# Routed gate and up weights in rows of 32 KB: one indexed transfer a quarter in a mixture-of-experts layer

**Profiler page.** One profiled execution on the slowest core, in us unless ns is written; L12 is line 12 of the kernel. 1 busy time (PEld: TensorE's weight loads), 2 busy tenths in 40 slices (PEclk: granted clock), 3 DMA queues, 4 the chain that ended last, 5 costly groups with the idle time before them and its releaser, 6 DMA issues.

```text
span 2504.9 us, 37693 instructions; the slowest of 8 cores (2438.5 to 2504.9 us)
## 1 busy us (share of the span) xinstructions
PE 2290.5 (91%) x13390; PEld 1144.5 (46%) x13390; DVE 851.3 (34%) x2114; ACT 736.0 (29%) x1410; POOL 531.7 (21%) x572
## 2 busy tenths in 40 slices
PE   4889999999999789999899989989979997999996
PEld 2445545545554434444444444444434443444443
DVE  3436667667678844374111011001101110111110
ACT  4544444444444411202222212211212121212221
POOL 0000000000000000111133342333423342334410
PEclk9999999999999889999999999999989998999998
DMA  8997888877789688849996999998899889979997
GB/s 202 196 134 104 114 124 107 117 122 108 110 126 138 151 178 172 182 81 157 223 200 124 205 181 215 187 204 205 153 205 208 191 150 206 206 166 161 216 206 173
DMA packets 97586, 413.74 MB, mean 165 GB/s; under 512 B 30464, under 2 KB 30720, under 8 KB 63616
## 3 DMA queue, kind: packets, MB, share of 16 engines
q0 software_dynamic: 91216, 373.56, 82.9%
q1 hardware_dynamic: 6192, 37.78, 4.9%
HBM read 824.48 MB, written 142.61 MB: 386 GB/s over the span
## 4 chain that ended last, share of the span: by engine, by line
PE 70%; DMA 19%; DVE 4%; issue 3%; ACT 1%; another core or an unknown queue 1%; POOL 1%; DVEq 0%; ACTq 0%; POOLq 0%; SPq 0%
PE psA L1063 23%; PE psD L1098 13%; PE psP L496 9%; PE psP L487 8%; DMA xg<-xln,tokx 5%; DMA ring<-wgu,iGU 5%; PE psW L352 4%; DMA wvb<-wv 4%; PE psP L478 3%; DMA wdr<-wdb,iD 3%; PE psPV L538 2%; PE psPT L527 2%; PE psS L513 2%; PE psT L1086 1%; DMA out<-yb 1%
## 5 line engine op out<-in xcount | busy, mean ns | idle before, releaser
L1063 PE MATMUL psA<-ring,XT 128*128 128x512 bf16 x3840 | 851.9, 382 | 9.6 <-DMA ring<-wgu,iGU 9.2
L1063 PEld LDWEIGHTS psA<-ring,XT 128*128 128x128 bf16 x3840 | 375.5, 98 | 457.0 <-issue 23.5
L1098 PE MATMUL psD<-wdr,hb 128*128 128x512 bf16 x1920 | 437.6, 388 | 41.2 <-ACT hb L1179 23.4
L1098 PEld LDWEIGHTS psD<-wdr,hb 128*128 128x128 bf16 x1920 | 188.2, 100 | 269.9 <-issue 64.2
L975 POOL DMA_INDIRECT ring<-wgu,iGU x206 | 205.4, 997 | 482.0 <-PE psA L1063 386.6
L1479 DVE COPY XT<-psT 128x1024 bf16<-128x1024 bf16 x104 | 67.6, 685 | 688.0 <-PE psT L1086 685.6
L496 PE MATMUL psP<-wvb,ln1T 128*128 128x512 bf16 x1024 | 243.5, 393 | 32.6 <-DMA wvb<-wv 32.6
L728 ACT ACTIVATE psb<-psS,st_at 128x512 bf16<-128x512 f32 (+1 forms) x320 | 205.2, 643 | 229.7 <-DVE st_at L593 225.3
L1473 DVE TENSOR_TENSOR hb<-psA,hb 128x512 bf16<-128x512 f32 x120 | 82.4, 690 | 486.0 <-PE psA L1063 467.9
L1173 ACT ACTIVATE hb<-psA,cst 128x512 bf16<-128x512 f32 x120 | 82.5, 687 | 537.4 <-PE psA L1063 530.2
L487 PE MATMUL psP<-ln1T,wkb 128*128 128x512 bf16 x1024 | 235.7, 384 | 0.0
(11 more groups left out here) (192 smaller groups left out, 1714.9 us busy)
## 6 DMA issues: line engine op xcount, KB each, us to landing
wdb<-wd POOLq DMA_DIRECT2D x64, 1024.0 KB, 23.8
xsl<-xkv SPq DMA_DIRECT2D x16, 1024.0 KB, 14.2
wvb<-wv POOLq DMA_DIRECT2D x4, 2048.0 KB, 21.7
wkb<-wk POOLq DMA_DIRECT2D x16, 512.0 KB, 7.6
wqb<-wq POOLq DMA_DIRECT2D x16, 512.0 KB, 16.9
x_res<-xkv SPq DMA_DIRECT2D x8, 1024.0 KB, 26.6
out<-x_res SPq DMA_DIRECT2D x8, 1024.0 KB, 8.3
ring<-sgu POOLq DMA_DIRECT2D x16, 512.0 KB
```

The costliest lines, as they stand in the source:

```text
L1063: mm = pe.matmul(psA[k % 4][:], XT[:, J % 8, ct, :], ring[q % NQ][:, ct, :], start=(ct == 0), stop=(ct == NCT - 1))
L1098: mm = pe.matmul(psD[d % 2][:], hb[J % 8][:, ic * 128:(ic + 1) * 128], wdr[co][:, ic, :], start=(ic == 0), stop=(ic == 7))
```

**Starting point.**

| what | value |
|---|---|
| median of 3 runs | 2512.15 us (2509.03 to 2548.41) |
| profiled execution | 2506.5 us, span of its slowest core (6) 2504.9 us |
| spans of the eight cores | 2438.5 to 2504.9 us |
| TensorE (PE) busy | 2290.5 us, 91% |
| GpSimd (POOL) busy | 531.7 us, 21% |
| queue of the indexed and casting transfers, share of 16 engines | 82.9% |

**Computes.**

```python
x = x + attention(layernorm(x))                      # 16 heads of 128, causal
h = layernorm(x).reshape(-1, 2048)
scores = sigmoid(h @ gate_w.T)                       # 16 experts
topk_idx = top_k(scores + expert_bias, 4)            # 4 experts a token
topk_w = scores[topk_idx] / sum(scores[topk_idx])
routed = sum over e of combine[:, e] * ((silu(h @ w_gate[e].T) * (h @ w_up[e].T)) @ w_down[e].T)
shared = (silu(h @ sw_gate.T) * (h @ sw_up.T)) @ sw_down.T
x = x + routed + shared                              # w_gate, w_up: 16 x 1024 x 2048; w_down: 16 x 2048 x 1024
```

**Patch.** The table of gate and up weights is laid out on the host in rows of 8192 float32 (32 KB), one row for each partition of a quarter, where it had rows of 4096 (16 KB), two for each partition. A quarter is then one transfer with one index a partition. The number of bytes, the slots and the waits are as before; the semaphore of the slot takes its 64 in one step.

```diff
-    d_wgu = ein("wgu", [NE * 8 * 128, 4096])
+    d_wgu = ein("wgu", [NE * 4 * 128, 8192])
...
-        iGU = at("iGU", [128, NU, 8], U32, RT)
+        iGU = at("iGU", [128, NU, 4], U32, RT)
...
             def load_quarter(q):
...
                 pool.wait_ge(s_gu, GK0[q - NQ + 1])
-                for c in range(2):
-                    pool.indirect_dma_start(
-                        out=ring[q % NQ][:, 8 * c:8 * c + 8, :].rearrange("p a b -> p (a b)"), out_offset=None,
-                        in_=d_wgu[:], in_offset=bass.IndirectOffsetOnAxis(
-                            ap=iGU[:, u, 2 * qq + c:2 * qq + c + 1], axis=0),
-                        bounds_check=last_gu, oob_is_err=False).then_inc(s_rq[q % NQ], 32)
+                pool.indirect_dma_start(
+                    out=flat(ring[q % NQ]), out_offset=None, in_=d_wgu[:],
+                    in_offset=bass.IndirectOffsetOnAxis(ap=iGU[:, u, qq:qq + 1], axis=0),
+                    bounds_check=last_gu, oob_is_err=False).then_inc(s_rq[q % NQ], 64)
...
-                ST(u2, ue, 1024.0, un, ALU.mult, ALU.add)
+                ST(u2, ue, 512.0, un, ALU.mult, ALU.add)
...
-                dve.tensor_tensor(iGU[:], bc(u2, 8), cb(c128[:, 0:8], NU), ALU.add).then_inc(s_ui, 1)
+                dve.tensor_tensor(iGU[:], bc(u2, 4), cb(c128[:, 0:4], NU), ALU.add).then_inc(s_ui, 1)
...
-        "wgu": np.ascontiguousarray(gate_up(wg, wu, True).reshape(NE * 8, 2, 128, 2048).transpose(0, 2, 1, 3)).reshape(-1, 4096), "wd": down(wd),
+        "wgu": np.ascontiguousarray(gate_up(wg, wu, True).reshape(NE * 4, 4, 128, 2048).transpose(0, 2, 1, 3)).reshape(-1, 8192), "wd": down(wd),
```

More of the change, by code:

```diff
@@ L963, in moe_pool @@
                       allow_small_or_imprecise_dtypes=True).then_inc(s_iot, 1)
-            last_gu, last_d = pool.to_reg(NE * 8 * 128 - 1), pool.to_reg(NE * 4 * 128 - 1)
+            last_gu, last_d = pool.to_reg(NE * 4 * 128 - 1), pool.to_reg(NE * 4 * 128 - 1)
             last_x = pool.to_reg(TL - 1)
@@ L1001, in moe_pool @@
                 if q == 4:
[L1002 to L1007, removed]
+                    pool.indirect_dma_start(
+                        out=flat(ring[4]), out_offset=None, in_=d_wgu[:],
+                        in_offset=bass.IndirectOffsetOnAxis(ap=iGU[:, ORD[0], 0:1], axis=0),
+                        bounds_check=last_gu, oob_is_err=False).then_inc(s_rq[4], 64)
                 else:
```

**Forecast.** TensorE and its transfer queue were taken to run nearly level in the routed stage, GpSimd not limiting. From 2,512 us, 6 us for GpSimd's issues and 3 us for the queue came off: 2,503 us, range 2,465 to 2,535 us.

**Outcome.** The edit saved 0.55% of the run time.

| what | before | after |
|---|---|---|
| median of 6 runs | 2530.28 us | 2498.26 us |
| ratio of the undisturbed runs, with 95% interval | 1 | 0.9945 (0.9926 to 0.9964) |
| profiled execution, span of its slowest core | 2504.9 us (core 6) | 2488.7 us (core 3) |
| spans of the eight cores | 2438.5 to 2504.9 us | 2436.1 to 2488.7 us |

Some executions of either kernel were held up by a lower clock on one die and stretch the plain medians, so the ratio is the measure: 0.55% of about 2,510 us is 14 us, with an interval of 9 to 19 us.

The account below looks back on a forecast made before the run.

Parts of the forecast that it names:

- within 2%: Whole run: measured time stays within 2% of the kernel before, chance 0.79; faster by over 2% 0.11, slower 0.10.
- The bound: Routed stage: TensorE's waits for gathered rows, ring quarters and down weights, 49.5 us or 2.0%, cap gains from faster transfers.
- GpSimd's time, put at 6 us: Ring-quarter issues on GpSimd: they hold 0.9% of the chain of waits, 12.6 us; half goes, saving 6 us.
- The queue, put at 3 us: Transfer queue, routed stage: fewer rows save 1% of its busy 1,111 us, 11 us; about 3 us reaches TensorE.
- The other side, 2,565 us: Ring rows of 32 KB move slower or spread worse, 5% or 56 us more queue time; slower by over 2%: 0.10.

**Why the prediction was nearly right, and where its sum was not.**

I predicted 2,503 us from 2,512, a gain of 9 us, and "within 2%"; measured was a ratio of 0.9945, a gain of 14 us (9 to 19). The main cause of the measured outcome is the number of indexed transfers: with one empty indexed transfer put back ahead of each of 103 quarters, and the rows still 32 KB, the kernel ran at 1.001 (0.9987 to 1.0034) of the one before, against 0.9945 without them. All of the gain went. It had three parts: GpSimd's issue time, its closing drain, and a lag of one die that the prediction did not have. That the total still fell well inside the range is in part luck: the parts it left out are worth some 9 us of 14, under 0.4% of the run.

*The bound.* I said that TensorE's waits for transfers, 49.5 us, cap what faster transfers can bring. Of these waits almost nothing came back: 48.0 us were left on the slowest core, and the mean of all eight cores was 43 us before and after. The gain came from elsewhere, so the cap was not what held it down.

*GpSimd's time, put at 6 us.* I took the 0.9% that the issues held in the chain of waits, 12.6 us, and halved it. With 113 us of computing put back on GpSimd in place of the 104 us removed, the kernel ran at 0.9964 (0.9949 to 0.9979), and with 234 us at 0.9975 (0.9962 to 0.9988). So this term is some 0.19%, 5 us, by the ratios, with intervals of several us, and 2 us by the routed stage (1363.0 against 1361.1 us). The term stands in kind and, as near as it can be measured, in size, though the halving was a guess.

*The queue, put at 3 us.* The step that failed is "if fewer rows saved 1% of the queue's busy time, that is 11 us, of which 3 reaches TensorE". The engines did save some 14 us: 4.7 us of packets of 4 bytes, which are the completions of 104 transfers and the skipped rows of empty units, and about 9 us of the ring's own. But no part of it is seen to reach TensorE, whose waits for transfers stayed as they were. Kernels with rows of 32 KB and more transfers lost the gain: with an empty indexed transfer beside each, the packets of 8 KB and over took 1,211 us of the engines (mean of eight cores), near the 1,209 us of the changed kernel and under the 1,219 us of the one before, yet the run took 1.001 of its time. (Whether the 9 us belong to the size of the rows isn't settled: two more kernels with rows of 32 KB, on another chip, had 1,216 and 1,221 us.) The empties' own packets could hide a few us of a gain from the rows, but with 113 us of computing in their place the die that does not lag gained 2.9 us, less than the drain alone, which leaves nothing for them there. (The average of 7.8 KB a packet, from which I argued that rows matter little, rests on a misread row: 29,328 is the count of packets under 8 KB. Those that are not tiny are 55,391 - 26,085 = 29,306, and the average comes out the same.)

*A lag of one die, not in the sum.* In place of the queue the runs showed this. In the kernel before, the slowest core of one die is 8 to 10 us behind that of the other, on each of three chips (2506.8 against 2498.2 us, 2505.8 against 2498.1, 2513.7 against 2503.8, means of 15 to 19 executions). It goes with TensorE's waits for the copies that VectorE (`XT`) and ScalarE (`hb`) make of its transposes, and waits whose releaser is not seen ("issue"). Core 5 before, the same core after, and core 1 with one empty transfer back (total, times, longest us, from 1110 us on):

```profile
PE psD L1098 <- ACT hb L1179: 29.0, 16, 4.2
PE psT L1077 <- DVE XT L1479: 12.7, 10, 2.3
PE psD L1098 <- issue: 3.5, 1, 3.5
```

```profile
PE psD L1094 <- ACT hb L1175: 24.7, 17, 1.5
PE psT L1073 <- DVE XT L1475: 8.2, 10, 0.8
```

```profile
PE psD L1103 <- ACT hb L1184: 23.6, 16, 1.6
PE psT L1082 <- DVE XT L1484: 22.2, 9, 5.3
PE psD L1103 <- issue: 8.2, 2, 6.5
```

The sum of these waits, as the mean of a die's four cores in one execution, and the change of the slowest core against the kernel before beside it, as means over executions (standard errors 1 to 2 us each). The lagging die is the one on which the kernel before was slower on that chip:

| kernel | waits, lagging die | waits, other die | slowest core, lagging die | slowest core, other die |
|---|---|---|---|---|
| before | 41.7 us | 32.9 us | | |
| changed | 33.4 us (first die) | 32.7 us | not measured by die | not measured by die |
| changed, one empty indexed transfer a quarter | 49.1 us | 33.0 us | +3.4 us | +0.5 us |
| changed, 62 us of computing | 33.1 us | 32.8 us | -14.5 us | -7.7 us |
| changed, 113 us of computing | 32.8 us | 32.7 us | -14.2 us | -2.9 us |
| changed, 234 us of computing | not comparable | 32.7 us | -7.7 us | +0.6 us |
| changed, one plain transfer a quarter | 32.9 us | 32.3 us | -11.3 us | -0.2 us |

So the lag comes with a second indexed transfer a quarter and not with computing on GpSimd or with a second plain transfer; with four indexed transfers a quarter the same waits were 120.7 us (rows of 8 KB) and 105.6 us (32 KB and three empties) on the first die and 41.4 and 32.3 us on the second, so it does not take skipped rows or a size of row. This also divides the routed stage: its 7.3 us are 14.1 us on the late cores of the lagging die and 0.6 us on those of the other. With 113 us of computing the gain was 9 us, of which the drain has 4.0; the other 5 us are what the slowest core gained when its die no longer lagged. What happens in the chip between these transfers and the late copies, and why it is one die, stays open.

*The drain, not in the sum.* 4.0 us of the gain came after the last scatter, where GpSimd's closing drain took 7.459 us before and 3.498 us after, the same on each of eight cores. It went back to 7.459 us with the empty transfers and stayed at 3.498 us with any amount of computing. No row that I read shows it, since it isn't counted as busy; the span minus the end of the last piece of the chain (2504.9 - 2488.57 - 1.57 us = 14.8 us) would have shown that something stands there. This is shown as a size and as bound to transfers issued in the routed stage; what the instruction does in that time is not: 104 such transfers more gave 7.459 us, 312 more gave 6.275 us, and 104 placed in attention gave nothing.

*The other side, 2,565 us* (2,512 + 56 is 2,568). It needed rows of 32 KB to move at a lower rate. They did not: the packets of 8 KB and over took 1,205 to 1,214 us of the engines against 1,212 to 1,222 us.

Put together, of about 14 us: 4 us drain (measured on every core), some 5 us GpSimd's issue time and some 5 us the lag of one die, the last two known to a few us each. The Trainium skill, page "DMA: Bandwidth & Descriptors", section on the anatomy of one DMA, gives each transfer of this queue a fixed 2 us, mostly the wait for its completion. Paid one after another that would be 208 us for 104 transfers, an estimate by that page. Here 104 transfers were worth 14 us in all, 0.13 us each, so in a queue that holds work that fixed time overlaps and does not add up. The same page's section on the descriptor swizzle has a 128-partition transfer write eight data descriptors and one completion on each of 16 engines; the packet counts agree, 16 small packets for each transfer and 128 for its rows.

**What to carry to other kernels.**

Where a queue is some 90% busy and the bytes are fixed, merging two indexed transfers into one brought half a per cent, and it came with the number of indexed transfers; no gain from the size of the rows was found. TensorE's waits for transfers did not tell of it, since they stayed as they were: compare the dies, and look also at waits that have nothing to do with a transfer. Transfers whose indices are all out of bounds are not free: 103 of them cost 0.65% here, so a static list with empty slots pays for them. And look at what stands between the last useful instruction and the end of the span: here a quarter of the gain was in a drain that no busy row counts.

**What the runs showed of the hardware that I had not expected.**

A skipped row of an indexed transfer is a packet of 4 bytes and not nothing: 103 empty transfers of 128 rows added 13,184 such packets and 1,648 completions. The packets of 4 bytes took 9 ns in the median, skipped rows and completions together.

GpSimd's closing drain had four lengths in ten kernels, equal on all cores of each: 3.498 us after the change and with added computing or early transfers, 4.560 us with 103 tiny plain transfers, 6.275 us with four transfers a quarter (empty or not), 7.459 us with two.

With four indexed transfers a quarter, engines on the first die started late on the results of TensorE. In the kernel with rows of 8 KB, core 2, around 1375 us (timeline: start, length, engine, line, operation, idle time before and its releaser):

```profile
1374.41 1.06 PE L1086 MATMUL psT<-ident,xg 128*128 128x128 bf16 x16
...
1378.38 0.99 POOL L975 DMA_INDIRECT ring<-wgu,iGU  x1 [0.30 <-issue]
1378.40 0.69 DVE L1479 COPY XT<-psT 128x1024 bf16<-128x1024 bf16 x1 [2.82 <-remote]
...
1383.56 0.99 POOL L975 DMA_INDIRECT ring<-wgu,iGU  x1 [0.30 <-issue]
1384.73 0.69 DVE L1479 COPY XT<-psT 128x1024 bf16<-128x1024 bf16 x1 [5.64 <-remote]
...
1389.66 1.01 ACT L1179 COPY hb<-psT 128x1024 bf16<-128x1024 bf16 x1 [17.76 <-remote]
```

TensorE had turned both halves of a tile by 1375.5 us, and VectorE copied them at 1378.40 and 1384.73 us, the second 5.64 us after it was free, while GpSimd issued one transfer after another. On that core TensorE waited for such copies and those of ScalarE, and on core 5 of the other die far less (total, times, longest us):

```profile
PE psD L1098 <- ACT hb L1179: 65.5, 17, 11.1
PE psT L1077 <- DVE XT L1479: 63.2, 8, 10.8
```

```profile
PE psD L1098 <- ACT hb L1179: 27.1, 17, 3.9
PE psT L1077 <- DVE XT L1479: 19.4, 10, 9.6
```

That is where the first die's 50 us and more went. By the records the late part is TensorE's signal and not the engine that waits for it: the semaphore for the second copy rose at 1384.64 us, 9.2 us after the last of the transposes had ended, and VectorE started 0.1 us later; for the copy at 1389.66 us by ScalarE the semaphore rose at 1389.58 us, 9.3 us after its transposes. (The ends of matmuls are modelled, but no more than 1.1 us long here.) It is seen with many indexed transfers issued in a row; what delays the signal, and why on one die, no run here tells.

The kernel before has it in small. On the four cores of its second die 7 to 14 copies a core began over 0.5 us after the transposes had ended with the copying engine free, 8 to 21 us in sum, and none on the first die; there it cost TensorE 9 us of waits. The changed kernel had 5 to 14 such copies on its first die, 7 to 17 us, and none on the second, but TensorE's waits were level (33.4 and 32.7 us).
